# Loading the w1 tiles in pairs, and placing the W, mask and first x loads after the group

**Profile.** The page is one execution under the profiler, slowest core; times in us unless marked ns, Lnnn a source line. Parts: engine busy times, 40 slices in busy tenths (PEclk is TensorE's granted clock), DMA queues, the critical chain, the costliest instruction groups (busy, mean ns, idle before and its releaser), DMA issues.

```text
span 1374.2 us, 20651 instructions; the slowest of 8 cores (1360.3 to 1374.2 us)
## 1 busy us (share of the span) xinstructions
PE 1273.8 (93%) x7425; PEld 636.1 (46%) x7425; DVE 670.6 (49%) x930; ACT 721.6 (53%) x570; POOL 239.9 (17%) x456
## 2 busy tenths in 40 slices
PE   3578877779899999999999999999999999999998
PEld 1233333333455555555555555555555555555554
DVE  1221112213255666656566565665656656566563
ACT  0000001001257777677776777767777677776771
POOL 4445656556500000000000000000000000000000
PEclk9688999999999999999999999999999999999999
DMA  8899999999954445544445444554445544455410
GB/s 120 104 149 164 153 170 166 169 157 171 159 116 93 92 93 107 112 104 93 95 103 115 103 93 96 106 114 100 93 95 109 110 102 93 96 109 114 97 32 31
DMA packets 90418, 154.48 MB, mean 112 GB/s; under 512 B 10192, under 2 KB 57296, under 8 KB 82384
## 3 DMA queue, kind: packets, MB, share of 16 engines
q0 software_dynamic: 64976, 109.11, 52.4%
q1 hardware_dynamic: 25344, 44.05, 9.3%
HBM read 245.43 MB, written 16.78 MB: 191 GB/s over the span
## 4 chain that ended last, share of the span: by engine, by line
PE 83%; DMA 13%; POOL 1%; issue 1%; DVE 0%; ACT 0%; DVEq 0%; POOLq 0%; ACTq 0%
PE pA L459 32%; PE pA L468 31%; DMA w1b<-w_in 9%; PE pX L148 8%; PE pA L390 6%; DMA pb<-w_in 4%; PE pA L384 3%; POOL w1b L366 1%; PE pX L143 1%; PE pA L463 1%; POOL pb L168 0%; DVE Ab L406 0%; POOL pb L203 0%; DVE w2T L158 0%; DVE os L501 0%
## 5 line engine op out<-in xcount | busy, mean ns | idle before, releaser
L459 PE MATMUL pA<-Ab,xnT 128*128 128x512 bf16 x2048 | 776.2, 379 | 1.8 <-DVE Ab L406 1.8
L468 PE MATMUL pA<-WmT,xnT 128*128 128x512 bf16 x1984 | 751.9, 379 | 0.0
L459 PEld LDWEIGHTS pA<-Ab,xnT 128*128 128x128 bf16 x2048 | 200.4, 98 | 228.9 <-issue 2.3
L468 PEld LDWEIGHTS pA<-WmT,xnT 128*128 128x128 bf16 x1984 | 194.2, 98 | 219.1
L275 DVE TENSOR_REDUCE stt<-xb 128x1 f32<-128x4096 bf16 x64 | 282.4, 4412 | 4.3 <-DMA xb<-x_in 4.3
L390 PE MATMUL pA<-w2T,w1b 128*128 128x512 bf16 x672 | 221.6, 410 | 62.9 <-DMA w1b<-w_in 58.9
L315 ACT ACTIVATE xn<-xb,stt 128x4096 bf16<-128x4096 bf16 x64 | 243.3, 3802 | 6.0
L270 ACT ACTIVATE xn<-xb 128x4096 bf16<-128x4096 bf16 x64 | 230.6, 3603 | 25.0 <-DMA xb<-x_in 23.5
L158 DVE COPY xnT<-pX 128x1024 bf16<-128x1024 bf16 x256 | 164.8, 685 | 100.6 <-PE pX L143 100.3
L366 POOL DMA_DIRECT2D w1b<-w_in x352 | 187.2, 554 | 126.3 <-PE pA L384 108.8
L247 POOL DMA_DIRECT2D xb<-x_in x62 | 32.9, 532 | 897.3 <-DVE gs L488 648.4
(11 more groups left out here) (38 smaller groups left out, 473.5 us busy)
## 6 DMA issues: line engine op xcount, KB each, us to landing
xb<-x_in POOLq DMA_DIRECT2D x62, 1024.0 KB, 8.8
w1b<-w_in POOLq DMA_DIRECT2D x320, 96.0 KB, 11.4
xrs<-xres_in SPq DMA_DIRECT2D x64, 256.0 KB, 6.0
out_t<-os SPq DMA_DIRECT2D x64, 256.0 KB, 5.8
smt<-sm_in SPq DMA_DIRECT2D x32, 256.0 KB, 7.7
pb<-w_in POOLq DMA_DIRECT2D x16, 256.0 KB, 16.3
pb<-W_in POOLq DMA_DIRECT2D x16, 256.0 KB, 11.9
fmu<-fm_in SPq DMA_DIRECT2D x16, 128.0 KB, 9.4
```

The source lines that it names most:

```text
L459: t.matmul(pY[:, :], xnT[c % 2][:, sc * 128:(sc + 1) * 128], Ab32[:, sc, :], start=(sc == 0), stop=(sc == SC - 1)))
L468: t.matmul(pF[:, :], xnT[c % 2][:, sc * 128:(sc + 1) * 128], WmT32[:, sc, :], start=(sc == 0), stop=False))
```

**Old kernel.**

| what | before |
|---|---|
| median of 2 runs | 1408.17 us (1376.75 to 1439.59) |
| time of the profiled execution | 1375.83 us |
| its span on the slowest core (core 3) | 1374.2 us |
| spans of the 8 cores | 1360.3 to 1374.2 us |
| mean granted clock, by core | 0.969 to 0.981 |
| TensorE busy | 1273.8 us, 93% of the span |
| chain that ended last | PE 83%, DMA 13%, POOL 1%, issue 1% |
| last w1 matmul of L384 begins | 369.3 us |

**Reference program.**

```python
def reference(x, w1, w2, b2, sparse_mask, W, mask):
    xn = _layernorm(x)
    attn = jnp.einsum('ds,td->st', w1, w2) * sparse_mask
    y = _gelu_exact(jnp.einsum('bds,st->bdt', xn, attn) + b2)
    ffn = jnp.einsum('bsh,oh->bso', xn, W * mask)
    return x + y + ffn
```

**Modification.** Two things change in the first stage. The sixteen w1 buffers become one tensor of 16 places, and one transfer, issued at every even d, fills two neighbouring places; it waits until both places' former tiles have been used, and both steps wait on its semaphore. And the block that stood at d = 17 goes to the group's end: group 0 issues W and mask quarters 0 and 1 there, before their transpositions, and each group g up to 6 issues those of group g + 1 after its own transpositions; the half x tiles of groups 4 to 7 follow.

```diff
-        w1b = [E(nc.sbuf_tensor(f"w1b{i}", [128, 384], BF16)) for i in range(16)]
+        w1b = E(nc.sbuf_tensor("w1b", [128, 16 * 384], BF16))
...
             for d in range(32):
-                if d == 17:
-                    if g <= 7:
-                        emit_wm_dve(2 * g)
-                        emit_wm_dve(2 * g + 1)
-                    if g in (4, 5, 6, 7):
...
                 n = g * 32 + d
-                wslot = f"w1b{n % 16}"
-                if n >= 16:
-                    pg, pd = divmod(n - 16, 32)
-                    W("gpsimd", ("mm1", (pg, pd)))
-                O("gpsimd", lambda g_, d=d, sb=sb, sz=sz, n=n, s=sems[wslot]:
-                  g_.dma_start(out=w1b[n % 16][:, 0:sz * 128],
-                               in_=w1_in[d * 128:(d + 1) * 128,
-                                         sb * 128:(sb + sz) * 128])
-                  .then_inc(s, 16), inc=wslot, n=16)
-                M(("w1_ld", (g, d)), wslot)
+                if d % 2 == 0:
+                    wslot = f"w1p{(n // 2) % 8}"
+                    if n >= 16:
+                        pg, pd = divmod(n - 16 + 1, 32)
+                        W("gpsimd", ("mm1", (pg, pd)))
+                    src_ap = w1_in[d * 128:(d + 2) * 128,
+                                   sb * 128:(sb + sz) * 128].rearrange(
+                        "(a p) c -> p a c", p=128)
+                    dst_ap = w1b.ap().rearrange(
+                        "p (s c) -> p s c", c=384)[:, n % 16:n % 16 + 2,
+                                                   0:sz * 128]
+                    O("gpsimd", lambda g_, sa=src_ap, da=dst_ap, s=sems[wslot]:
+                      g_.dma_start(out=da, in_=sa).then_inc(s, 16),
+                      inc=wslot, n=16)
+                    M(("w1_ld", (g, d)), wslot)
+                    MS[("w1_ld", (g, d + 1))] = MS[("w1_ld", (g, d))]
...
+            if g == 0:
+                emit_wm_dve(0)
+                emit_wm_dve(1)
             if g <= 7:
                 emit_wm_pe(2 * g)
                 emit_wm_pe(2 * g + 1)
+            if g + 1 <= 7:
+                emit_wm_dve(2 * (g + 1))
+                emit_wm_dve(2 * (g + 1) + 1)
+            if g in (4, 5, 6, 7):
...
```

More of the change, by code:

```diff
@@ L91, in build_program @@
                     + [f"fmu{i}" for i in range(2)]
-                    + [f"w1b{i}" for i in range(16)]
+                    + [f"w1p{i}" for i in range(8)]
                     + [f"smt{i}" for i in range(3)]
@@ L384, in build_program @@
                           t.matmul(pA[b + j][:, :],
-                                   w1b[n % 16][:, j * 128:(j + 1) * 128],
+                                   w1b.ap()[:, (n % 16) * 384 + j * 128:
+                                            (n % 16) * 384 + (j + 1) * 128],
                                    w2T32[:, d, :], start=(d == 0),
@@ L414, in build_program @@
                 emit_wm_pe(2 * g + 1)
+            if g + 1 <= 7:
+                emit_wm_dve(2 * (g + 1))
+                emit_wm_dve(2 * (g + 1) + 1)
+            if g in (4, 5, 6, 7):
+                cw, half = divmod(g - 4, 2)
+                xslot = f"xb{cw % 3}"
+                O("gpsimd", lambda g_, c=cw, h=half, s=sems[xslot]:
+                  g_.dma_start(out=xb[c % 3][:, h * 2048:(h + 1) * 2048],
+                               in_=x_in[c * 128:(c + 1) * 128,
+                                        h * 2048:(h + 1) * 2048])
+                  .then_inc(s, 16), inc=xslot, n=16)
+                if half == 1:
+                    M(("xb_ld", cw), xslot)
+                    rslot = f"xrs{cw % 4}"
+                    O("sync", lambda sy, c=cw, s=sems[rslot]:
+                      sy.dma_start(out=xrs[c % 4][:, :],
+                                   in_=xres_in[c * 128:(c + 1) * 128, :])
+                      .then_inc(s, 16), inc=rslot, n=16)
+                    M(("xr_ld", cw), rslot)
             if g == 8:
```

**Predicted.** Transfers were taken to pace the first stage and matmuls to bound the untouched second. The sum was 1375.8 - 10 (small packets) - 6 (moved loads) + 2 (mask multiplies, pairs), or 1362 us, range 1332 to 1380 us.

**Outcome.** Run time went down by 0.52%.

The changed kernel took 1370.1 us (median; before in the same comparison 1376.7), a ratio of 0.9948 with an interval of 0.9934 to 0.9963: about 7 us less, half a per cent. In some executions the cores of one die run at a lower granted clock and take some per cent longer (one of the two behind the median of 1408.17 us was such a one), so medians here are over all runs, and every ratio compares the undisturbed ones only.

A forecast was written before the change was run, and what follows sets the result against it.

The forecast's parts named there:

- The pairing saves 10 us of small packets: First stage, w1 transfers: 352 become 176, so 2,816 small packets go; at most 17 us per engine, counted as 10 us saved.
- The moved loads save 6 us in the first group: First group: loads placed after it no longer block GpSimd; the last w2 quarters go out about 6 us earlier, saving 6 us.
- Two microseconds back for the mask multiplies and for pairs: First stage: mask multiplies after the first group's evictions hold TensorE, and pairs need both halves landed; 2 us lost.
- The rival: First stage: reloading by pairs takes about one tile of 16 out of flight, 21 us; 1397 us without other savings.

**Why the prediction was right in direction and wrong in size.**

The forecast was 14 us less, 1362 us; the change took 7 us off, 1370.1 us. The main cause of the measured gain is that one stand of GpSimd in the first group has gone. Before, its list held the load of a W quarter at d = 17, which waits for the transposition that frees its buffer; GpSimd stood there for 14.58 us, and behind it stood eight w1 tiles and the last four w2 quarters, whose buffers were free or came free meanwhile: with the loads moved it issued all of these in that time. The transfers ran short: 98 GB/s between 36.8 and 51.3 us and 76 GB/s from there to 60 us, where the changed kernel moved 144 and 137 GB/s. The first group ended at 84.1 us before and at 74.9 us after (means over eight cores). With the W and mask loads of group 0 alone moved, the kernel took 0.9961 of the time before (0.9946 to 0.9976), 5 us, and that group ended at 72.6 us; with all the loads moved and the w1 tiles left single, 0.9934 (0.9913 to 0.9955), 9 us; with the loads of the later groups alone moved, 0.9992 (0.9980 to 1.0004), with the first group ending at 84.4 us.

*The pairing saves 10 us of small packets.* This is the step that failed: the term was mis-sized, 10 us forecast where the packets that went were worth 3.7 us at most and no gain was measured. Loading the tiles in pairs and leaving the other loads in place took 1.0015 of the time before (1.0000 to 1.0029): between nothing and 4 us lost. The price of a small packet was wrong: it was the queue's mean over all packets, 97 ns, marked down by judgement to about 57. The packet records of core 1 hold 10,049 packets of 4 bytes with 179.5 us in all before and 7,233 with 119.9 us after, so each of the 2,816 that went had cost 21 ns, and over sixteen engines they are 3.7 us. Even these 3.7 us did not show in the time. Whether they reached the transfers is open: between 100 and 320 us the eight cores moved 168 GB/s in the mean with pairs alone and 166 before, and 167 with the loads moved, paired or not. With pairs alone the first group ended 2 us later than before, which may have eaten them; no run separates that. By their count the small packets are the semaphore writes, 16 to a transfer that raises its semaphore by 16. The page of the Trainium skill "DMA: Bandwidth & Descriptors", section "Anatomy of one DMA — SWDGE (gpsimd) path", calls the semaphore write "essentially free". The records agree in kind: 21 ns beside some 97 ns for a w1 row.

*The moved loads save 6 us in the first group.* Right in mechanism, and too small. The last w2 quarters went out 9 to 13 us earlier, not 6, and the w1 tiles that no longer stood behind the W load, left out of that term, filled the transfers meanwhile: 149 GB/s instead of 110 between 40 and 75 us. That is 1.4 MB, worth 8 us at the 165 GB/s of the rest; the first group ended 9 us earlier, and the move alone measured 9 us (6 to 12). The forecast had looked for its larger gain between 100 and 320 us, where the transfers never ran short; the groups that fall there took as long as before.

*Two microseconds back for the mask multiplies and for pairs.* The hold of TensorE was larger than I counted: it waits 10 us in all for mask multiplies in the changed kernel, 5.5 us of it at once. But it is not plain time. With pairs, all loads moved and the first multiplies put ahead of the evictions, those waits fell to 1.3 us, the waits for w1 tiles rose from 42.6 to 51.0 us, and the ratio was 0.9933 (0.9914 to 0.9952) beside 0.9948 (0.9934 to 0.9963) for the change. A gain of a few tenths of a per cent may be in it; it was not resolved.

*The rival: a pair is reloaded only when both its tiles are used, which takes a tile out of flight, 21 us.* It did not come. The pairs alone lost 4 us at most, and the change with 18 places for tiles instead of 16 gave 0.9938 (0.9921 to 0.9955), beside 0.9948 for the change, with a pair landing after 13.5 us instead of 11.6 and the rate at 164 GB/s for 163. Two more places were not shown to help; up to some 4 us are not excluded, and whether the small loss of the pairs, if it is one, comes from the coarser reloading stays open.

So the sum had the right sign by the wrong term: 10 us expected from the pairs were about 0 and at most 3.7, and 6 us expected from the moved loads were about 9. The stated range, 1332 to 1380 us, holds the time without any gain too (1376.7 us), so that 1370.1 lies in it is no support for the sum.

**What to carry to other kernels.**

When transfers pace a stage, ask first in which stretch they ran below their own best rate, and which wait in the issuing engine's list let them run dry; a load that must wait for a consumer belongs behind every load that need not. Price a packet by its own kind, not by the queue's mean: here the mean of 97 ns stood beside 21 ns for the packets that went. Fewer and larger transfers with the same rows are worth no more than that; look for it in the end of each group over all cores, since the rates of single cores differ by more than such a gain. A change with two parts is worth nothing as evidence for either until each has run alone.

**What the runs showed of the hardware that I had not expected.**

In these runs a stand of the issuing engine cost only what the transfers already queued could not cover. In the changed kernel GpSimd stands 9.49 us at 54 us, just after four w2 quarters, three pairs and two W quarters have been issued, and between 53.9 and 65 us the core still moved 155 GB/s; the stand of 14.58 us before left it at 98. With group 0's loads alone moved, GpSimd did not stand at the loads of group 1 (it waited 8.63 us for matmuls a little later), and the time, 0.9961, was no lower for it.

GpSimd's issue of a pair, 256 rows, took 710 ns beside 554 ns for 128 rows: a transfer of twice the rows cost it 28% more, and the 62 us that it saved brought no time with pairs alone (1.0015): it waits for matmuls between its issues, 126.3 us before them in the kernel before and 180.4 us in the changed one.
